# Padded slots for the split weights and queries: each matmul group gets its own address difference between stationary and moving operand

**Profile.** The page is one execution under the profiler, slowest core; times in us unless marked ns, Lnnn a source line. Parts: engine busy times, 40 slices in busy tenths (PEclk is TensorE's granted clock), DMA queues, the critical chain, the costliest instruction groups (busy, mean ns, idle before and its releaser), DMA issues.

```text
span 223.9 us, 4345 instructions; the slowest of 8 cores (222.5 to 223.9 us)
## 1 busy us (share of the span) xinstructions
PE 215.5 (96%) x1114; PEld 181.2 (81%) x1114; DVE 142.9 (64%) x324; ACT 121.6 (54%) x275; POOL 137.7 (61%) x146
## 2 busy tenths in 40 slices
PE   7599999999999999999999999999999999998995
PEld 6389888888888888888888888888888888676884
DVE  2475776575757665757884747474747477468473
ACT  2345776464646565656475656575656555155110
POOL 2426576767686979696978686868697924010500
PEclk9999999999999999999999999999999999999999
DMA  5944405784918060605050506050501010000002
GB/s 130 285 147 142 143 1 97 206 202 165 258 46 247 36 190 0 187 0 192 1 189 3 188 1 188 1 192 1 187 13 37 1 49 0 0 0 3 1 4 94
DMA packets 7609, 21.42 MB, mean 96 GB/s; under 512 B 1632, under 2 KB 2016, under 8 KB 7456
## 3 DMA queue, kind: packets, MB, share of 16 engines
q1 hardware_dynamic: 7296, 21.13, 31.6%
q10 hardware_dynamic: 288, 0.00, 0.1%
HBM read 20.61 MB, written 0.52 MB: 94 GB/s over the span
## 4 chain that ended last, share of the span: by engine, by line
PE 89%; DMA 3%; DVE 2%; ACT 2%; issue 1%; SPq 0%; POOL 0%; DVEq 0%; ACTq 0%; POOLq 0%
PE score_ps L458 19%; PE q_ps L429 6%; PE q_ps L430 6%; PE k_ps L430 6%; PE k_ps L429 6%; PE q_ps L431 6%; PE k_ps L431 6%; PE out_ps L429 3%; PE out_ps L430 3%; PE out_ps L431 3%; PE vc_ps L431 3%; PE vc_ps L430 3%; PE vc_ps L429 3%; DMA w_raw<-in_w_first 3%; PE k_ps L452 1%
## 5 line engine op out<-in xcount | busy, mean ns | idle before, releaser
L353 POOL TENSOR_TENSOR w_sp<-w_raw,w_sp 128x512 fp32r<-128x512 f32 x47 | 62.9, 1342 | 9.3 <-ACT w_sp L709 6.1
L886 DVE TENSOR_REDUCE negm<-score_ps 128x1 f32<-128x512 f32 x63 | 43.1, 690 | 33.8 <-PE score_ps L458 33.7
L743 ACT ACTIVATE E<-score_ps,negm 128x512 f32<-128x512 f32 x63 | 43.3, 691 | 25.6 <-DVE negm L886 25.4
L458 PE MATMUL score_ps<-qk 128*128 128x512 f32 x189 | 48.4, 391 | 0.0
L458 PEld LDWEIGHTS score_ps<-qk 128*128 128x128 f32 x189 | 34.4, 188 | 6.7 <-issue 0.2
L709 ACT ACTIVATE w_sp<-w_raw 128x512 fp32r<-128x512 f32 x48 | 30.0, 625 | 5.9 <-DMA w_raw<-in_w_first 5.9
L905 DVE SCALAR_TENSOR_TENSOR acc<-E,rz,acc 128x256 f32<-128x256 f32 x45 | 26.2, 582 | 8.2 <-DVE rz L893 8.2
L350 POOL TENSOR_TENSOR acc_sp<-acc,ones 128x256 fp32r<-128x256 f32 x15 | 9.2, 614 | 28.4 <-DVE acc L905 28.4
L429 PE MATMUL q_ps<-xT,w_sp 128*128 128x512 f32 x60 | 23.5, 392 | 0.0
L430 PE MATMUL q_ps<-xT,w_sp 128*128 128x512 f32 x60 | 23.5, 392 | 0.0
L431 PE MATMUL q_ps<-xT,w_sp 128*128 128x512 f32 x60 | 23.3, 389 | 0.0
(11 more groups left out here) (212 smaller groups left out, 422.4 us busy)
## 6 DMA issues: line engine op xcount, KB each, us to landing
w_raw<-in_wqkv SPq DMA_DIRECT2D x15, 768.0 KB, 5.8
wo_raw<-in_wo SPq DMA_DIRECT2D x16, 256.0 KB, 3.5
x_rows<-in_x SPq DMA_DIRECT2D x4, 256.0 KB, 5.1
W_raw<-in_WT SPq DMA_DIRECT2D x1, 1024.0 KB, 8.1
w_raw<-in_w_first SPq DMA_DIRECT2D x3, 256.0 KB, 7.6
xaw_raw<-in_xaw SPq DMA_DIRECT2D x1, 640.0 KB, 6.6
BT_raw<-in_BT SPq DMA_DIRECT2D x1, 512.0 KB, 5.8
bias_b<-in_bias SPq DMA_DIRECT2D x1, 256.0 KB, 4.7
```

What stands on the lines that cost most here:

```text
L353: return nc.gpsimd.tensor_tensor(dst, src, hi.bitcast(fp32), ALU.subtract)
L458: return nc.tensor.matmul(score_bank(h, t)[:, :], qk[:, h % 2, 0, fq, t * P:(t + 1) * P], qk[:, h % 2, 1, fk, :], start=start, stop=stop)
L743: nc.scalar.activation(E[:, h % 2, t], score_bank(h, t)[:, :], ACT.Exp, bias=negm[:, h % 2, t:t + 1], accum_out=zsum[:, h % 2, t:t + 1])\
L886: nc.vector.tensor_reduce(negm[:, h % 2, t:t + 1], score_bank(h, t)[:, :], AX.X, ALU.max, negate=True).then_inc(max_ready, 1)
```

**Timings so far.**

- time, median of 3 runs: 224.85 us (224.65 to 225.19)
- profiled execution, its own time: 225.54 us
- its span, slowest core (all cores): 223.9 us (222.5 to 223.9)
- PE (TensorE matmul) busy: 215.5 us, 96%, 1114 matmuls
- PEld (TensorE weight load) busy: 181.2 us, 81%
- DVE (VectorE) busy: 142.9 us, 64%
- POOL (GpSimd) busy: 137.7 us, 61%
- ACT (ScalarE) busy: 121.6 us, 54%
- chain that ended last, share of PE: 89%
- granted TensorE clock: 1.0 (0.999 on one core)

**Reference program.**

```
def attn(x, w_qkv, w_o):                       # 16 heads of 128, width 512
    q, k, v = split(x @ w_qkv)
    probs = softmax(q @ k.T / sqrt(128))
    values = einsum('bhqk,bhkd->bhkd', probs, v)   # v times the column sums of probs
    return values @ w_o

x = x + attn(layernorm(x), w_qkv, w_o)
x = x + xattn(layernorm(x), ctx, mask)         # 64 memory rows, masked softmax
x = x + ffn(layernorm(x), W, bias, router, A, B, gates)   # base product + top-2 low-rank experts
```

**Modification.** The split weights, the split output weights and the split queries move into flat tensors of slots. A slot is 32 words (128 bytes) longer than its 1024 words, and inside it the data begin 4 to 32 words late: `W_SHIFT` has one such shift for each of q, k, v in even and in odd heads, `Q_SHIFT` and `WO_SHIFT` one each for even and odd heads. High and low part of one group stand 512 words apart in the same slot. The order of the slots in `w_flat` is by parity and then by q, k, v; before it was by parity, high or low, and then q, k, v. Keys get a tensor of their own, `k_sp`. The instructions, their order, their shapes and all waits stay the same; only addresses differ, and the tiles allocated behind these move by the padding. `xT`, the moving operand of the projections, stays where it was.

```diff
+        W_SLOT = 2 * D + 32
+        W_SHIFT = ((4, 8, 32), (24, 28, 8))
+        Q_SHIFT = (12, 20)
+        WO_SHIFT = (32, 28)
...
-        w_sp = sb("w_sp", [P, 2, 2, 3, NK * DH], f32r)
+        w_flat = sb("w_sp", [P, 6 * W_SLOT], f32r)
         wo_raw = sb("wo_raw", [P, 2, D])
-        wo_sp = sb("wo_sp", [P, 2, 2, D], f32r)
-        qk = sb("qk", [P, 2, 2, 2, SQ], f32r)
+        wo_flat = sb("wo_sp", [P, 2 * W_SLOT], f32r)
+        q_flat = sb("q_sp", [P, 2 * W_SLOT], f32r)
+        k_sp = sb("k_sp", [P, 2, 2, SQ], f32r)
...
+        def slot(flat, n, shift, f, first=0, count=D):
+            at = n * W_SLOT + shift + f * D + first
+            return flat[:, at:at + count]
+
+        def w_sp(par, f, c, first=0, count=D):
+            return slot(w_flat, par * 3 + c, W_SHIFT[par][c], f, first, count)
+
+        def wo_sp(par, f):
+            return slot(wo_flat, par, WO_SHIFT[par], f)
+
+        def q_sp(par, f, first=0, count=SQ):
+            return slot(q_flat, par, Q_SHIFT[par], f, first, count)
...
             def project(c, h, dst, at):
                 pe.wait_ge(w_split, 3 * h + c + 1)
                 for k in range(NK):
-                    mm = halves(dst, lambda f: w_sp[:, h % 2, f, c, k * DH:(k + 1) * DH],
+                    mm = halves(dst, lambda f: w_sp(h % 2, f, c, k * DH, DH),
                                 lambda f: xT[:, f, k, at], k == 0, k == NK - 1)
                 return mm
...
-                    return nc.tensor.matmul(score_bank(h, t)[:, :], qk[:, h % 2, 0, fq, t * P:(t + 1) * P],
-                                            qk[:, h % 2, 1, fk, :], start=start, stop=stop)
+                    return nc.tensor.matmul(score_bank(h, t)[:, :], q_sp(h % 2, fq, t * P, P),
+                                            k_sp[:, h % 2, fk, :], start=start, stop=stop)
...
                     mm = halves(out_ps[t][:, :], lambda f: val_sp[:, f, t * P:(t + 1) * P],
-                                lambda f: wo_sp[:, h % 2, f], h == 0, False)
+                                lambda f: wo_sp(h % 2, f), h == 0, False)
```

More of the change, by code:

```diff
@@ L356, in w_low @@
                 pool.wait_ge(w_hi, 3 * h + c + 1)
-                low(w_sp[:, h % 2, LO, c], w_raw[:, h % 2, c], w_sp[:, h % 2, HI, c]).then_inc(w_split, 1)
+                low(w_sp(h % 2, LO, c), w_raw[:, h % 2, c], w_sp(h % 2, HI, c)).then_inc(w_split, 1)
             def wo_low(h):
                 pool.wait_ge(wo_hi, h + 1)
-                low(wo_sp[:, h % 2, LO], wo_raw[:, h % 2], wo_sp[:, h % 2, HI]).then_inc(wo_split, 1)
+                low(wo_sp(h % 2, LO), wo_raw[:, h % 2], wo_sp(h % 2, HI)).then_inc(wo_split, 1)
             def split_sums(h):
@@ L451, in first_part @@
                 for k in range(NK):
-                    mm = nc.tensor.matmul(dst, w_sp[:, 0, fw, c, k * DH:(k + 1) * DH], xT[:, fx, k, at],
+                    mm = nc.tensor.matmul(dst, w_sp(0, fw, c, k * DH, DH), xT[:, fx, k, at],
                                           start=start and k == 0, stop=stop and k == NK - 1)
@@ L708, in w_high @@
                     act.wait_ge((q_proj, k_proj, v_proj)[c], h - 1)
-                nc.scalar.activation(w_sp[:, h % 2, HI, c], w_raw[:, h % 2, c], ACT.Copy).then_inc(w_hi, 1)
+                nc.scalar.activation(w_sp(h % 2, HI, c), w_raw[:, h % 2, c], ACT.Copy).then_inc(w_hi, 1)
             def wo_high(h):
@@ L714, in wo_high @@
                 wait(act, o_done, h - 1)
-                nc.scalar.activation(wo_sp[:, h % 2, HI], wo_raw[:, h % 2], ACT.Copy).then_inc(wo_hi, 1)
+                nc.scalar.activation(wo_sp(h % 2, HI), wo_raw[:, h % 2], ACT.Copy).then_inc(wo_hi, 1)
             def x_high(t):
@@ L726, in q_high @@
                 wait(act, s_done, (h - 1) * NT)
-                nc.scalar.activation(qk[:, h % 2, 0, HI], q_ps[:, :], ACT.Copy, scale=SCALE).then_inc(q_hi, 1)
+                nc.scalar.activation(q_sp(h % 2, HI), q_ps[:, :], ACT.Copy, scale=SCALE).then_inc(q_hi, 1)
             def k_high(h):
                 act.wait_ge(k_proj, h + 1)
-                nc.scalar.activation(qk[:, h % 2, 1, HI], k_ps[:, :], ACT.Copy).then_inc(k_hi, 1)
+                nc.scalar.activation(k_sp[:, h % 2, HI], k_ps[:, :], ACT.Copy).then_inc(k_hi, 1)
             def copy_values(h):
@@ L752, in _ @@
             act.wait_ge(q_own_proj, 1)
-            nc.scalar.activation(qk[:, 0, 0, HI, own], q_own_ps[:, 0:OWN], ACT.Copy, scale=SCALE).then_inc(q_own_hi, 1)
+            nc.scalar.activation(q_sp(0, HI, own.start, OWN), q_own_ps[:, 0:OWN], ACT.Copy, scale=SCALE).then_inc(q_own_hi, 1)
             x_high(2)
@@ L760, in _ @@
             act.wait_ge(q_proj, 1)
-            nc.scalar.activation(qk[:, 0, 0, HI, rest], q_rest_ps[:, 0:OWN], ACT.Copy, scale=SCALE).then_inc(q_hi, 1)
+            nc.scalar.activation(q_sp(0, HI, rest.start, OWN), q_rest_ps[:, 0:OWN], ACT.Copy, scale=SCALE).then_inc(q_hi, 1)
             w_high(1, V)
@@ L874, in q_low @@
                 dve.wait_ge(q_hi, h + 1)
-                nc.vector.scalar_tensor_tensor(qk[:, h % 2, 0, LO], q_ps[:, :], SCALE,
-                                               qk[:, h % 2, 0, HI].bitcast(fp32), ALU.mult, ALU.subtract)\
+                nc.vector.scalar_tensor_tensor(q_sp(h % 2, LO), q_ps[:, :], SCALE,
+                                               q_sp(h % 2, HI).bitcast(fp32), ALU.mult, ALU.subtract)\
                     .then_inc(q_split, 1)
@@ L880, in k_low @@
                 dve.wait_ge(k_hi, h + 1)
-                nc.vector.tensor_tensor(qk[:, h % 2, 1, LO], k_ps[:, :], qk[:, h % 2, 1, HI].bitcast(fp32),
+                nc.vector.tensor_tensor(k_sp[:, h % 2, LO], k_ps[:, :], k_sp[:, h % 2, HI].bitcast(fp32),
                                         ALU.subtract).then_inc(k_split, 1)
@@ L971, in _ @@
             dve.wait_ge(w_split, 1)
-            nc.vector.tensor_tensor(w_sp[:, 0, LO, K], w_raw[:, 0, K], w_sp[:, 0, HI, K].bitcast(fp32), ALU.subtract)\
+            nc.vector.tensor_tensor(w_sp(0, LO, K), w_raw[:, 0, K], w_sp(0, HI, K).bitcast(fp32), ALU.subtract)\
                 .then_inc(w_split, 1)
             dve.wait_ge(q_own_hi, 1)
-            nc.vector.scalar_tensor_tensor(qk[:, 0, 0, LO, own], q_own_ps[:, 0:OWN], SCALE,
-                                           qk[:, 0, 0, HI, own].bitcast(fp32), ALU.mult, ALU.subtract)\
+            nc.vector.scalar_tensor_tensor(q_sp(0, LO, own.start, OWN), q_own_ps[:, 0:OWN], SCALE,
+                                           q_sp(0, HI, own.start, OWN).bitcast(fp32), ALU.mult, ALU.subtract)\
                 .then_inc(q_own_split, 1)
@@ L981, in _ @@
             dve.wait_ge(q_hi, 1)
-            nc.vector.scalar_tensor_tensor(qk[:, 0, 0, LO, rest], q_rest_ps[:, 0:OWN], SCALE,
-                                           qk[:, 0, 0, HI, rest].bitcast(fp32), ALU.mult, ALU.subtract)\
+            nc.vector.scalar_tensor_tensor(q_sp(0, LO, rest.start, OWN), q_rest_ps[:, 0:OWN], SCALE,
+                                           q_sp(0, HI, rest.start, OWN).bitcast(fp32), ALU.mult, ALU.subtract)\
                 .then_inc(q_split, 1)
```

**After the run.** New time over old: 1.0123, so slower.

The changed kernel takes 228.05 us, the median of six executions, against 224.82 us before; the ratio is 1.0123, with a 95% interval of 1.0101 to 1.0145. Two of the six executions were disturbed (253 us) and the ratio leaves them out; the other four took 227.5 to 228.4 us, their median is 227.65, so the loss to explain is some 2.8 us.

A forecast was written before the change was run, and what follows sets the result against it. TensorE was taken to bound the loop. About 880 matmuls losing 6 ns each would give 5.3 us; half, 2.6 us, was taken off 224.8 us, for a forecast of 222.3 us, range 218.8 to 226.2.

The forecast's parts named there:

- TensorE bounds the loop, every nanosecond of a step counts, and nothing else changes: In the loop: TensorE never idles, a head takes 11.24 us, other engines are a third idle and unchanged.
- Part of the 13 ns that each matmul pays beyond its columns may be a clash between the weight load and the moving reads, and the addresses decide it: At every matmul: next weight load may clash with present moving reads; 56 x 13 ns, some 0.73 us of a head.
- Half the stationary columns save 3 ns, so a whole load costs 6: Eight matmuls with 64 stationary columns step by 117 ns, with 128 by 120; a whole load may cost 6 ns.
- The queries' 229 ns show that the step is not fixed: Queries from 65.36 to 68.11 step by 229 ns with the same shapes, against 227, so the step is not quite fixed.
- Half of about 880 matmuls gain: 54 of 56 matmuls per head plus first projections: 6 ns less each is 5.3 us; half taken, 2.6 us.
- If the 13 ns are a fixed price of changing weights, nothing moves: At every matmul: the time stays 224.8 us; chance of within 0.2% 0.33.
- The other side: off its boundary a stationary slice needs one more read and steps take 232 ns, 229.2 us: At about 880 matmuls: 232 instead of 227 ns, 5 ns each, 229.2 us; chance of slower by over 0.2% 0.20.

**Why the prediction was wrong.**

The prediction was 222.3 us, faster by 1.1%; measured were 228.05 us, slower by 1.2%. The main cause of the loss is that the shifts and paddings put stationary and moving operands at pairs of addresses at which the stream of weight loads and 512-column matmuls does not settle at its step of 226.7 ns and goes on at about 233 ns. That is shown three ways. In the changed kernel the loop is 2.80 us longer (keys 1.14, queries 0.81, scores 0.52, output projections 0.32), while values and column sums, with 256 columns, change by 0.02 us. With all shifts and paddings put back to zero, in otherwise the same changed kernel, the loop is 162.81 us against 162.82 before, and the ratio of the times 1.0011 (0.998 to 1.0041). And in a measuring stretch behind the kernel before, in which only TensorE worked, at the full clock, twelve 512-column matmuls took 2.72 us at differences of 0, 60, 64, 68 and 124 words (4 bytes each) between the two addresses and 2.76 to 2.81 us at the others; the single steps of the loop's keys (11, 4, 5 ns too long, again and again) come back there at the same difference.

Point by point:

- *TensorE bounds the loop, every nanosecond of a step counts, and nothing else changes.* Right. The 2.80 us by which the loop grew are the 1.2% of 224.8 us.
- *Part of the 13 ns that each matmul pays beyond its columns may be a clash between the weight load and the moving reads, and the addresses decide it.* That addresses decide the step was right. This step failed in its direction: it took a difference of a multiple of 512 bytes for the state with the clash, from which other addresses could only gain. For 512 columns it was one of the best that were measured: of 34 differences none brought the mean step below 226.7 ns, five stayed there and the rest rose, to between 228.5 and 234.7 ns. What the old addresses gave was not 6 ns to be won but 6 ns already avoided.
- *Half the stationary columns save 3 ns, so a whole load costs 6.* This was the thin support of the step above: two tail rows, 117 and 120 ns. The matmuls with 128 stationary columns step by 120.0 ns on all eight cores before. Those with 64 do not agree: at the same addresses their mean step runs from 113.3 to 116.9 ns from core to core before the change, and from 113.3 to 117.3 after; the row below, of one core after, gives (1.07 - 0.28)/7 = 113 ns. So half the columns did save something, 3 to 7 ns, but one row of each kind gives no price, and neither row had another pair of addresses in it. That the saving could be had by moving a tile was an assumption.
- *The queries' 229 ns show that the step is not fixed.* Right, and this row held the answer. Before the change, in every head behind the first, the first five query matmuls behind the 256-column ones lost 6, 9, 1, 6 and 4 ns and all later ones nothing. A step that falls to one exact value and stays is a stream that settles into something good, and the change took away what it settled into.
- *Half of about 880 matmuls gain.* Wrong with the above. Hardly anything gained: the values 0.02 us over the whole loop. Keys lose 6.3 ns each, queries 4.5 (they had already lost 27 ns a group of twelve before), and the output projections of even heads 43 ns a group of six while those of odd heads lose 3. The 880 was too many as well: of the 56 matmuls of a head only the 42 with 512 columns lost.
- *If the 13 ns are a fixed price of changing weights, nothing moves.* The step did move, upward; but below 226.7 ns no 512-column stream came, so for these none of the 13 ns was shown to be removable. With 256 columns some were: a difference of 16 words brought the step from 120 to 113.2 ns in the measuring stretch and from 119.4 to 117.8 ns when the value weights alone were shifted so in the loop (224.51 us).
- *The other side: off its boundary a stationary slice needs one more read and steps take 232 ns, 229.2 us.* Right in sign and nearly in size (233 ns, 228.05 us), but given a chance of only 0.20 and a mechanism that is not sufficient. With the differences kept and all operands shifted by 48 bytes the kernel did take 227.5 us; with the keys' stationary operands 240 and 272 bytes off it took 225.01 us, and the keys stepped by 226.7 ns. Differences of 64 and 128 bytes keep all starts on 64-byte boundaries and cost 6.8 and 6.6 ns in the measuring stretch.

The tail row of the changed kernel, the timeline of TensorE on its slowest core (start us, duration us):

```profile
209.27 1.07 PE L651 MATMUL score_ps<-xT,xaw_sp 128*64 128x256 f32 x8
```

Three rivals are out. The variety of the differences is not the cause: one difference of 12 words everywhere took 227.71 us, and differences that vary too, but within 4 words of 256 bytes, took 225.01 us. The new order of the tiles is not: with all shifts and paddings at zero it cost nothing. Nor do the tiles moved by the padding explain the loss: with paddings near 256 bytes they moved as well, by 1536 bytes instead of 1280, at 225.01 us, and the same excess appears where no other engine works.

The step of 226.7 ns is 512/2.4 + 13.3 ns. The Trainium skill, in "TensorE: Matmul & The Clock Gate", section "Back-to-back issue gap", gives an isolated gap of N/2.4 + 2.5 ns, some 216 ns for 512 columns, and says that for a stream of weight loads and matmuls this counts too much at 512 columns. By that formula, an estimate, some 11 of the 13 ns would be removable; none of the 512-column streams here, each matmul with its own weight load in f32r, settled below 226.7 ns, so for this stream the measurement decides. The Trainium skill says in "SBUF — State Buffer", section "SBUF: two separate sides", that TensorE does not wait for the other engines at SBUF. The runs agree as far as they go: the whole excess of 6 to 8 ns appears with the other engines idle. What they show beside it is that TensorE's step depends on the addresses of its own two operands, taken together.

What stays open is the rule behind the pairs. The runs show a period of 256 bytes in the difference, common shifts of 64, 128 and 256 bytes that end at the same step and of 16 and 48 that do not, and no run shows why. A shift of the moving operand alone was not measured. The state in which a group is entered decides its first steps (at a difference of zero 0, 0, 0 ns too long or 9, 1, 6 ns, by what ran ahead); whether it also decides the step that lasts is open. It may: the same pair of starts cost the output projections 3 ns a group in the changed kernel and 40 ns with the paddings near 256 bytes.

**What to carry to other kernels.**

When TensorE is the bound, read its step from start to start and look at whether it settles at one value: a step that is exactly the same for many matmuls may be a state worth keeping, and what a padding does has to be worked out for both operands: the place of each and the difference between them. Here operands whose addresses differ by a multiple of 256 bytes and which start on 64-byte boundaries kept the best step for 512 columns; tiles whose sizes are multiples of 512 bytes give that for nothing. A map of differences takes one run, if the differences are put behind the kernel's last matmul, but what it promises has to be measured again in the loop.

**What was not expected of the hardware.**

- Twelve 512-column matmuls with weight loads take 2.72 to 2.81 us depending on where their operands stand, with a period of 256 bytes in 15 of the 16 pairs of differences that test it (4 against 68 words is the other), and the pattern of single steps repeats to within 1 ns over heads and cores (keys: 11, 4, 5 ns over 226.7, again and again).
- With 256 moving columns the map is another: differences of 16, 48, 80 and 112 words step by 113.2 ns instead of 120. In the loop the same 16 words gave 117.8 ns and took 0.27 us off the loop; so one difference can have more than one settled step.
- A change between 512 and 256 columns upsets the stream: before the change it cost 27 ns in the scores and 27 ns in the queries of each head behind the first, while the first value matmul was 7 ns shorter than the others.
